# Result rows scattered to their tokens beside the expert passes, and the norm's weight and bias on GpSimd

**Profile.** How to read it: one execution, slowest core, us unless ns; L and a number is a source line. 1 busy time by engine, 2 the same in 40 slices (tenths; PEclk the granted TensorE clock), 3 DMA queues, 4 the chain that set the end, 5 groups by cost and what they waited for, 6 DMA issues and landing times.

```text
span 746.2 us, 22128 instructions
## 1 busy us (share of the span) xinstructions
PE 588.5 (79%) x7081; PEld 388.2 (52%) x7081; DVE 586.5 (79%) x1523; ACT 478.6 (64%) x1179; POOL 399.4 (54%) x625
## 2 busy tenths in 40 slices
PE   1799999999899999996135789999888998777521
PEld 0466666666566666665112466666666666443200
DVE  4688888888988788886269888888888888993296
ACT  0477667766576566673022699999999997444463
POOL 3134444444444777772776254444555553677882
PEclk9999999999999899997555699999999999777555
DMA  9999999950000000000121123333333331122141
GB/s 210 351 291 286 289 290 288 287 147 0 0 0 1 19 25 18 18 24 5 35 89 61 57 72 121 122 114 115 125 119 123 117 111 46 51 52 53 42 112 47
DMA packets 126475, 80.84 MB, mean 108 GB/s; under 512 B 10936, under 2 KB 117312, under 8 KB 126400
## 3 DMA queue, kind: packets, MB, share of 16 engines
q1 hardware_dynamic: 121264, 70.89, 31.9%
q0 software_dynamic: 5136, 9.02, 4.5%
HBM read 18.85 MB, written 49.55 MB: 92 GB/s over the span
## 4 chain that ended last, share of the span: by engine, by line
PE 26%; DVE 22%; ACT 18%; issue 17%; POOL 12%; DVEq 2%; DMA 1%; SPq 1%; ACTq 0%; POOLq 0%
POOL experts_sb L572 8%; PE m_ps L1098 4%; ACT rot L739 4%; DVE mneg L1212 3%; ACT pexp L741 3%; PE p_ps L1052 3%; ACT vd L741 3%; PE e_ps L1110 2%; PE e_ps L900 2%; ACT vd L664 2%; DVE rot L1254 2%; ACT early L717 2%; PE m_ps L886 2%; PE p_ps L1075 2%; DVE rot L1256 1%
## 5 line engine op out<-in xcount | busy, mean ns | idle before, releaser
L1212 DVE TENSOR_REDUCE mneg<-m_ps 128x4 bf16<-128x512 f32 x128 | 84.7, 683 | 15.9 <-PE m_ps L886 15.6
L623 ACT ACTIVATE pexp<-e_ps 128x512 f32<-128x512 f32 x128 | 73.2, 600 | 36.0 <-PE e_ps L919 33.5
L572 POOL DMA_INDIRECT experts_sb<-ybuf,slots x64 | 64.0, 1000 | 28.3 <-issue 19.0
L1098 PE MATMUL m_ps<-xs,wb 128*128 128x512 f16 x276 | 75.4, 383 | 2.1 <-ACT xs L749 2.1
L509 POOL DMA_INDIRECT xbuf<-x,slots x64 | 64.2, 1004 | 16.9 <-issue 15.5
L1061 PE MATMUL yq_ps<-kv,tri_sb 128*128 128x360 f32 x128 | 51.9, 534 | 13.5 <-DVE pr L1466 10.7
L517 POOL COPY xn_all<-early 128x128 f32<-128x128 f32 (+1 forms) x32 | 12.9, 402 | 89.9 <-DVE early L1222 89.8
L900 PE MATMUL e_ps<-early 128*128 128x256 bf16 x256 | 51.2, 281 | 4.8 <-DVE early L1297 3.9
L936 PE MATMUL yq_ps<-pexp,vd 128*32 128x128 f32 x512 | 51.1, 291 | 0.2
L566 POOL TENSOR_TENSOR pexp<-rot,pexp 128x512 f16<-128x512 f32 x24 | 27.3, 1157 | 41.2 <-DVE kv L1441 25.8
L916 PE MATMUL e_ps<-qt,early 32*64 32x128 f16 x512 | 45.6, 225 | 0.0
(11 more groups left out here) (221 smaller groups left out, 1965.2 us busy)
## 6 DMA issues: line engine op xcount, KB each, us to landing
xbuf<-zero_sb SPq DMA_DIRECT2D x71, 256.0 KB, 4.0
ybuf<-zero_sb SPq DMA_DIRECT2D x71, 256.0 KB, 3.6
wb<-experts_sb SPq DMA_DIRECT2D x46, 256.0 KB, 2.3
xs<-xbuf SPq DMA_DIRECT2D x23, 256.0 KB, 2.7
ybuf<-vd SPq DMA_DIRECT2D x23, 256.0 KB, 2.2
experts_sb<-in_experts_w SPq DMA_DIRECT2D x8, 512.0 KB, 7.4
x_all<-in_x SPq DMA_DIRECT2D x8, 256.0 KB, 5.4
xbuf<-x,slots POOLq DMA_INDIRECT x64, 2.3
```

The source lines that it names most:

```text
L572: nc.gpsimd.indirect_dma_start(yg[:, n, k, b * C:b * C + C], None, ybuf, bass.IndirectOffsetOnAxis(ap=slots[:, k, B * n + b:B * n + b + 1] ...
L623: nc.scalar.activation(pexp[:, j, :, :], e_ps[j % 2][:, :, :], ACT.Exp, scale=float(D) ** -0.5).then_inc(exp_ready.sem, 1)
L1098: last = nc.tensor.matmul(u_ps[f % 2], wb1[:, i % 2, f, a, :], xg16[:, i % 2, b, :], start=k == 0, stop=k == len(PARTS) - 1)
L1212: nc.vector.tensor_reduce(mneg[:, n.batch, j // 2, (j % 2) * NG:(j % 2) * NG + NG], m_ps[j % 2][:, :, :], AX.X, ALU.max, negate=True).then ...
```

**Timings so far.**

| what | value |
| --- | --- |
| median of 3 runs | 746.97 us (742.71 to 748.08) |
| the profiled execution (its span) | 746.2 us |
| busy: PE, VectorE, ScalarE, GpSimd | 588.5, 586.5, 478.6, 399.4 us |
| busy in the passes, 500 to 600 us: PE, VectorE, ScalarE, GpSimd | 90.4, 83.5, 92.8, 50.5 us |
| granted PE clock, 500 to 600 us, and 690 to 747 us | 1.00 and 0.50 |
| 64 indirect gathers (L572), mean of one | 1000 ns, one every 1.25 us |
| GpSimd's low part of a hidden block (L566), mean of one | 1156 to 1159 ns, four a pass |
| last group's tail: sum into the rows 0.70, statistics 4 x 0.281 and 4 x 0.153, deviation 0.69 and 1.50, one 128x512 step of VectorE 0.69 | us |
| indirect gathers run | 638.6 to 726.5 us |

**Task.**

```python
def _L1_ffn_ref(hidden_states, router_w, router_b, w1, b1, w2, b2, ln_w, ln_b):
    ...
    logits = flat @ router_w.T + router_b
    topk_vals, topk_idx = jax.lax.top_k(logits, TOP_K)          # 2 of 8 experts
    topk_w = jax.nn.softmax(topk_vals, axis=-1)
    for e in range(n_exp):
        cw = jnp.sum(jnp.where(topk_idx == e, topk_w, 0.0), axis=-1)
        y = jax.nn.gelu(flat @ w1[e].T + b1[e], approximate=False)
        y = y @ w2[e].T + b2[e]
        out = out + y * cw[:, None]
    out = out.reshape(b, s, h) + hidden_states
    return _layernorm(out, ln_w, ln_b)
...
xn = _layernorm(x, axis=-1)
s = _L1_attn_ref(xn, L1_attn_W_in, L1_attn_W_out)       # Chebyshev attention
g = _silu(_L1_ffn_ref(xn, ...))
x = x + s * g
```

**Change tried.** Each of a token's two row copies now carries a number in the same row of `xbuf`, one word ahead of or behind the 128 words of data, that says where its result belongs. VectorE takes the smaller of the two words (`destinations`), the other being the filler. The store to `ybuf` by SyncE is gone; GpSimd scatters the four blocks of each pass to the token-ordered buffer `ytok` by indirect transfers, three a pass beside the low parts and the rest after them. The 64 gathers become eight plain loads of 512 KB. Rows are loaded into three buffers instead of two, results kept in seven instead of two. The zero fill of `ybuf` is gone. In the tail, weight and bias of the norm move from VectorE to GpSimd, the rounds become one per group, and three groups may be in work at a time. All weighting and summing of groups comes after the attention's last tile.

```diff
+ROW = C + 2
+RING = 7
+LOADS = 3
+PER_STEP = 3
...
             def load_rows(i):
 
-                after(sp, s_rows_transposed, i - 1)
+                after(sp, s_rows_transposed, i - LOADS + 1)
+                after(sp, s_dest, i - LOADS + 1)
                 place = sp.value_load(owner[0:1, 1, i:i + 1], min_val=0, max_val=BLOCKS - 1)
-                sp.dma_start(xin[:, i % 2, :, :], xbuf[bass.ds(place * SLOT, SLOT), :].rearrange("(k p) c -> p k c", p=P)).then_inc(s_rows_in[i % 2], 16)
-
-            def store(i):
-
-                sp.wait_ge(s_y_copied, i + 1)
...
+                sp.dma_start(xin[i % LOADS], xbuf[bass.ds(place * SLOT, SLOT), :].rearrange("(p k) c -> p k c", k=BLK)).then_inc(s_rows_in[i % LOADS], 16)
+
+            def fetch(n):
+
+                sp.dma_start(yg[:, n, :, :].rearrange("p k c -> p (k c)"),
+                             ytok[0:2 * B * T, :].rearrange("(p n r) c -> p n (r c)", p=P, n=TAUS)[:, n, :]).then_inc(s_gathered[n], 16)
...
                     load_rows(i + 3)
                 if 0 <= i < PASSES - 2:
                     load_up(i + 2)
-                if 0 < i <= PASSES:
-                    store(i - 1)
                 if 0 <= i < PASSES - 2:
                     load_down(i + 2)
+            for i in range(RING):
+                sp.wait_ge(s_rows_out[i], 16 * BLK * len(range(i, PASSES, RING)))
+            for n in range(TAUS):
+                fetch(n)
...
+            def scatter(j):
+
+                i, k = j // BLK, j % BLK
+                if k == 0:
+                    pool.wait_ge(s_dest, i + 1)
+                    pool.wait_ge(s_y_copied, i + 1)
+                nc.gpsimd.indirect_dma_start(ytok, bass.IndirectOffsetOnAxis(ap=dest[:, i, k:k + 1], axis=0), ysb[:, i % RING, k, :], None,
+                                             bounds_check=2 * B * T - 1, oob_is_err=False).then_inc(s_rows_out[i % RING], 16)
...
+            def affine(n):
+
+                y = y2[n % DEEP]
+                pool.wait_ge(s_normed, B * (n + 1))
+                nc.gpsimd.tensor_tensor(y, y, lnw_sb[:, :].unsqueeze(1).to_broadcast([P, B, C]), ALU.mult).then_inc(s_affine, 1)
+                pool.wait_ge(s_affine, 2 * n + 1)
+                nc.gpsimd.tensor_tensor(y, y, lnb_sb[:, :].unsqueeze(1).to_broadcast([P, B, C]), ALU.add).then_inc(s_affine, 1)
...
             for i in range(PASSES):
-                low_parts(i)
...
+                pool.wait_ge(s_keys, keys_steps(i + LEAD) + 4)
+                for f in range(FB):
+                    low_part(i, f)
+                    if i >= 2 and f < PER_STEP:
+                        scatter(sent_back)
+                        sent_back += 1
+            for j in range(sent_back, BLK * PASSES):
+                scatter(j)
+            for n in range(TAUS):
+                deviation(n)
+                if n:
+                    affine(n - 1)
+            affine(TAUS - 1)
...
+            def destinations(i):
+
+                at = xin[i % LOADS]
+                dve.wait_ge(s_rows_in[i % LOADS], 16 * (i // LOADS + 1))
+                nc.vector.tensor_tensor(dest[:, i, :], at[:, :, 0], at[:, :, ROW - 1], ALU.min).then_inc(s_dest, 1)
+
...
                     clip(c + AHEAD)
                 if c == 0:
                     weights_of_two()
+                if 0 <= c - LEAD < PASSES:
+                    destinations(c - LEAD)
...
+            for n in range(TAUS + 2):
+                if n < TAUS:
+                    spread(n)
+                if n >= 2:
+                    product(n - 2)
+                if n < TAUS:
+                    centre(n)
+                if n >= 2:
+                    gate(n - 2)
```

More of the change, by code:

```diff
@@ L9 @@
 BF16 = mybir.dt.bfloat16
+I32 = mybir.dt.int32
 ALU = mybir.AluOpType
@@ L52 @@
 BLOCKS = PASSES - 1 + E * E - 2 * B * T // SLOT + 1
-GATE = 4
-ROUNDS = [(0, 5), (5, 6), (6, 7), (7, 8)]
+DEEP = 3
 BANKS = 3
@@ L122, in carries @@
     return c - c // TAUS
-def round_of(n):
-    return sum(lo <= n for lo, _ in ROUNDS)
 def halves(ap):
@@ L146, in program @@
 def program(nc, x, proj_w, ffn_w, alpha, bias0, out_w, rope, eye, win_max, win_exp, pair_sel,
[L147 removed]
+            router_w, router_b, cheb_w, cheb_out_w, tri, descend, earlier, slot_tab, dest_ids, experts_w, b1, b2, ln_w, ln_b, out):
     ctx = ExitStack()
@@ L237, in program @@
         slots = sb("slots", [P, 2, NT], mybir.dt.int32)
-        x16 = sb("x16", [P, NT, 2 * C], F16)
-        zero_sb = sb("zero_sb", [P, 2 * C], F16)
+        x32 = sb("x32", [P, NT, ROW])
+        ids_sb = sb("ids_sb", [P, 2, NT])
+        dest = sb("dest", [P, PASSES, BLK], I32)
+        zero_sb = sb("zero_sb", [P, ROW])
         wb1 = sb("wb1", [P, 2, FB, 2, P], F16)
@@ L272, in program @@
         cheb = early1[:, :].rearrange("p (m j w) -> p j m w", m=5, j=ORD)
-        xin, xg16 = (xs[:, 2 * i:2 * i + 2, :, :, :].rearrange("p b h s d -> p (b h s d)") for i in range(2))
-        xin = xin.rearrange("p (i k c) -> p i k c", i=2, k=BLK)
+        xg16 = xs[:, 2:4, :, :, :].rearrange("p b h s d -> p (b h s d)")
+        rooms = [xs[:, 0:2, :, :, :].rearrange("p b h s d -> p (b h s d)").bitcast(F32),
+                 vd[:, :, :, :, :].rearrange("p a b i w -> p (a b i w)")[:, FB * B * P:],
+                 x32[:, :, :].rearrange("p t c -> p (t c)")[:, RING * BLK * C:]]
+        xin = [room[:, 0:BLK * ROW].rearrange("p (k c) -> p k c", k=BLK) for room in rooms]
         xg16 = xg16.rearrange("p (i s t) -> p i s t", i=2, s=2)
-        ysb = vd[:, :, :, :, :].rearrange("p a b i w -> p (a b i w)")[:, FB * B * P:FB * B * P + 2 * BLK * C].rearrange("p (i k c) -> p i k c", i=2, k=BLK)
+        ysb = x32[:, :, :].rearrange("p t c -> p (t c)")[:, 0:RING * BLK * C].rearrange("p (i k c) -> p i k c", i=RING, k=BLK)
+        x16 = x32[:, :, :].bitcast(F16)
         s1_all = xn1t_all
@@ L280, in program @@
                vd[:, :, :, :, :].rearrange("p a b i w -> p (a b i w)")[:, 0:FB * B * P]]
+        cwt = [hid[n // 4][0:E, (n % 4) * B * P:(n % 4 + 1) * B * P].rearrange("e (b c) -> e b c", b=B) for n in range(TAUS)]
         hid = [a.bitcast(F16).rearrange("p (s f t) -> p s f t", s=2, f=FB) for a in hid]
@@ L284, in program @@
         w16 = experts_sb[:, :, :].bitcast(F16).rearrange("p k (s c) -> p k s c", s=2)
-        res1, e3 = (gel[i].rearrange("p (b c) -> p b c", b=B) for i in range(2))
-        res, y2, e2 = [res0, res1], [y2, y3], [e2, e3]
+        res1, e3, y4, e4 = (gel[i].rearrange("p (b c) -> p b c", b=B) for i in range(4))
+        res4 = wb1[:, 0, :, :, :].rearrange("p f s c -> p (f s c)").bitcast(F32).rearrange("p (b c) -> p b c", b=B)
+        res, y2, e2 = [res0, res1, res4], [y2, y3, y4], [e2, e3, e4]
         yg = experts_sb[:, :, :].rearrange("p (n k b) c -> p n k (b c)", k=2, b=B)
@@ L295, in program @@
         count_ps = yq_ps[:, 0, 2 * P:4 * P]
-        xbuf = nc.dram_tensor("xbuf", (BLOCKS * SLOT, 2 * C), F16, kind="Internal").ap()
-        ybuf = nc.dram_tensor("ybuf", (BLOCKS * SLOT, C), F32, kind="Internal").ap()
-        s_out = [sem(f"s_out{i}") for i in range(2)]
+        xbuf = nc.dram_tensor("xbuf", (BLOCKS * SLOT, ROW), F32, kind="Internal").ap()
+        ytok = nc.dram_tensor("ytok", (2 * B * T + 1, C), F32, kind="Internal").ap()
+        s_out = [sem(f"s_out{i}") for i in range(DEEP)]
+        s_ids = sem("s_ids")
+        s_dest = sem("s_dest")
+        s_affine = sem("s_affine")
         s_late_weights = sem("s_late_weights")
@@ L311, in program @@
         s_scattered = sem("s_scattered")
-        s_gathered = [[sem(f"s_gathered{n}_{k}") for k in range(2)] for n in range(TAUS)]
+        s_gathered = [sem(f"s_gathered{n}") for n in range(TAUS)]
         s_up_in = [sem(f"s_up_in{i}") for i in range(2)]
         s_down_in = [sem(f"s_down_in{i}") for i in range(2)]
-        s_rows_in = [sem(f"s_rows_in{i}") for i in range(2)]
-        s_rows_out = [sem(f"s_rows_out{i}") for i in range(2)]
+        s_rows_in = [sem(f"s_rows_in{i}") for i in range(LOADS)]
+        s_rows_out = [sem(f"s_rows_out{i}") for i in range(RING)]
         s_x = [sem(f"s_x{i}") for i in range(3)]
@@ L433, in _ @@
             sp.wait_ge(s_cleared, 1)
[L434 to L437, removed]
+            for i in range(BLOCKS):
+                sp.dma_start(xbuf[SLOT * i:SLOT * i + SLOT, :].rearrange("(p k) c -> p k c", k=BLK),
+                             zero_sb[:, :].unsqueeze(1).to_broadcast([P, BLK, ROW])).then_inc(s_zeroed, 16)
             def load_up(i):
@@ L478, in _ @@
                     load_up(i + 2)
-                if 0 < i <= PASSES:
-                    store(i - 1)
                 if 0 <= i < PASSES - 2:
                     load_down(i + 2)
+            for i in range(RING):
+                sp.wait_ge(s_rows_out[i], 16 * BLK * len(range(i, PASSES, RING)))
+            for n in range(TAUS):
+                fetch(n)
             for n in range(TAUS):
                 sp.wait_ge(s_result, n + 1)
```

(133 more changed lines are left out.)

24 lines of the change are left out of this document (5 added, 19 removed).

**After the run.** Run time went up by 16.0%.

The changed kernel takes 863.79 us (861.92 to 865.11, four runs) against 744.84 us for the kernel before in the same comparison: a ratio of 1.160, 95% interval 1.155 to 1.165. The profiled execution took 861.5 us against 746.2 us.

What follows compares the result with a forecast made beforehand. The prediction took the passes to be bound by weights' loads waiting behind the destinations: 12.2 to 12.5 us a period instead of 9.10, twenty times. Sum: 747 + 64 - 8 (tail) = 803 us, between 782 and 822.

Steps and rivals of the forecast that it cites:

- this loop: In the passes: clip, destinations, rows' load, weights' load and next up matmul follow each other, in twenty iterations; 62 to 68 us more.
- The loop's length, 12.2 to 12.5 us: Period of a pass with the new wait, against 9.10 us before: 3.1 to 3.4 us more.
- the 7.9 us: Within an iteration: clip and destinations end about 7.9 us after the first up matmul, with a slightly shorter path through ScalarE.
- the fall of the clock: PE in the new gaps: a falling clock would take the time above the sum of 803 us; no size given.
- the estimate left 1.5 us: End of an iteration: projection starts 6.4 us after the first up matmul, clip and destinations end at about 7.9 us.
- The way from the destinations to the next up matmul: SyncE's loads: 0.8 us for the rows' load, 1.1 us until the weights' load, 2.3 to 2.6 us until landed.
- the landing: End of the loads in each period: 2.3 to 2.6 us until up weights and bias have landed.
- The terms as written: Period of the passes: 7.9 us to the destinations' end, then 0.8, 1.1 and 2.3 to 2.6 us, given as 12.2 to 12.5.
- That the scatters fit into GpSimd's idle time: In the passes: the three scatters of a pass fit into GpSimd's idle time; no time was added for them.
- The tail, 8 us gained: Behind the attention: the gathers' waiting until 729.4 us vanishes; end at 738 us instead of 746 us.
- seven rounds of 6.6 us: Tail of eight groups: some 9 us to fill, seven rounds (spread 2.5, deviation 2.2, centre 0.3, gate 1.5), 9 us to drain.

**Why the prediction was right in its direction and too low in its size.**

The main cause of the measured outcome is the order of waits in front of the weights' load. The rows' load of pass `i + 3` waits for the destinations of pass `i`, which VectorE takes at the very end of its iteration; SyncE issues the up weights of pass `i + 2` only after it, and PE's next iteration starts with the matmuls that read them. PE waited 20 times, 83.8 us in all, for the bias load that ends this chain. With the destinations taken at the start of the iteration and nothing else changed, the kernel took 757.9 us instead of 863.8 us; with nothing but a wait of the rows' load for VectorE's clip at the end of the iteration added to the kernel before, 851.2 us (one run) instead of 747.1 us. With the up weights loaded ahead of the rows in the changed kernel, it took 781.2 us (one run).

- **That this loop would form, and that the kernel would be slower: right.** The prediction read from the instruction order that the projection, the clip, the destinations, two loads and the first up matmul of the next iteration would follow each other, 20 times. The trace shows the chain in this order, and the first two runs above confirm it from both sides.

- **The loop's length, 12.2 to 12.5 us: too short for the kernel as it is, 15.4 us measured over 19 periods.** The step that failed is the 7.9 us from an iteration's first up matmul to the end of its destinations. It was taken from durations at the full PE clock, and the fall of the clock was named only as something that could come on top, so it stood in the sum with nothing. In the changed kernel the granted clock is 0.84 between 440 and 600 us against 1.00 before. PE is idle for 3.8 to 6.5 us in each iteration, and behind it the up matmuls take 1.44 us instead of 0.81 us and the sums 2.61 us instead of 1.37 us. From the first up matmul to the end of the destinations are 9.8 to 11.2 us, 10.6 us on average of the 20 iterations. With 14 extra matmuls in the gap, which keep the clock at 1.00 and whose result is thrown away, this way was 8.3 us, the period 13.1 us, and the kernel took 820.7 us (one run): 43 us less for more work. That is the larger part of the 61 us between the 803 us predicted and the 863.8 us measured. The Trainium skill, "TensorE: Matmul & The Clock Gate", "What's actually happening", puts it that "the default state is throttled, and activity releases the throttle"; the two kernels, with and without work in the gap, agree.

- **The remaining 18 us (803 to 820.7): terms that were mis-sized.** At the full clock, with the extra matmuls, the period of 13.1 us is 0.6 to 0.9 us above the estimate, 12 to 18 us over 20 iterations. The way from the first up matmul to the end of the destinations was 8.3 us instead of 7.9 us: from the projection on it took 2.06 us where the estimate left 1.5 us. The way from the destinations to the next up matmul was put at 4.2 to 4.5 us and took 4.5 to 5.0 us; what was too small in it is the landing, put at 2.3 to 2.6 us, while in the changed kernel PE starts 2.9 us behind the weights' issue on average, as the bias load is issued 0.64 us later still. (The terms as written, 7.9, 0.8, 1.1 and 2.3 to 2.6 us, add up to 12.1 to 12.4 us and not to 12.2 to 12.5 us.) The destinations took 0.46 us and ended 0.03 us behind the end of a GpSimd operation that had begun before them (585.76 against 585.73 us); with no GpSimd operation beside them (430.81 us) they took 0.15 us.

- **That the scatters fit into GpSimd's idle time: right only because PE waits.** As soon as the loads are early again, they cost. With the destinations first the period was 10.05 us instead of 9.10 us and VectorE was busy for 155.8 of 160 us; with the scatters of the first 16 passes left out as well, it was 9.10 us and 737.8 us instead of 757.9 us. A scatter or gather alone does no harm to VectorE: a two-operand step of VectorE kept its 0.29 us beside the gathers of the kernel before and, 22 times, beside a scatter. But each scatter of 0.99 us pushes GpSimd's next tensor operation later, and there the step of 0.17 us took 1.17 us and the destinations 1.35 us, both ending together with GpSimd's operation. The Trainium skill, "SBUF — State Buffer", "SBUF: two separate sides", states that a VectorE operation in a 2-port mode, or with two inputs in SBUF against a GpSimd operation that reads SBUF, and the GpSimd operation take a shared pair of ports as an exclusive lock for the whole instruction, and that the one that starts first gets it. The 0.17 us step agrees with it, as it starts 0.04 us behind GpSimd's operation, and so do the three such meetings in the kernel before (1.12 us each). The order of starts does not fit everywhere: the destinations' row starts 0.15 us ahead of GpSimd's operation, and six steps started 0.5 to 0.7 us ahead of it, beside the scatter in front of it, and yet all ended with it.

- **The tail, 8 us gained, from 9 us to fill, seven rounds of 6.6 us and 9 us to drain: right in size, in part by luck.** From the attention's last step to the end the kernel took 72.6 us before and 65.8 us after, 6.8 us less. But the seven rounds took 43.0 us instead of 46.2 us (two of 3.4 and 4.4 us, five of 7.04 us), and what is before and behind them took 22.8 us instead of 18 us; the two errors nearly cancel. The last scatter ended at 789.7 us, 6.0 us ahead of the end of the attention's last step.

What stays open: the passes begin 5.3 us earlier after the change (411.7 against 417.0 us), but the kernel before with the one wait added, whose code is the same up to there, begins them at 412.3 us, so this need not come from the change. With the wait alone the period was 14.5 us on average against 15.4 us in the changed kernel. Of that 0.9 us, 0.4 us is the destinations' step behind the clip and 0.1 us the way through the loads. The other 0.4 us lies between the first up matmul and the projection: this stretch took 8.6 to 9.1 us in 11 of 20 iterations of the changed kernel and in 5 of 20 with the wait alone, and 7.5 to 8.0 us in the rest. Why it is long more often is not shown.

**What to carry to other kernels.**

When a transfer gets a new wait, list what stands behind it in the same engine's order: the wait is paid by the most urgent of those, not by the transfer itself. A small instruction that releases a buffer belongs as early in its engine's order as its inputs allow; here its place alone was worth 106 us of 864. And once a new gap appears in front of PE, take the matmuls behind it at the lower clock level, and ask of work added to GpSimd what it pushes later, not only how busy it makes the engine.

**What the runs showed of the hardware that was not expected.**

- Gaps of 3.8 to 5.1 us in PE's work, one in each iteration of about 15 us, came with a granted clock of 0.84 on average between 440 and 600 us. With the same gaps filled with throw-away matmuls the clock was 1.00, and so it was with the destinations taken first, where PE's waits for the bias load were 1.6 us at most.
- A short step of VectorE can last as long as the GpSimd operation beside it: one of 128x16 elements took 0.17 us alone and mostly 1.10 to 1.22 us beside a 128x512 tensor operation of GpSimd. Beside an indirect transfer of GpSimd a two-operand step of 128x128 elements kept its 0.29 us, 22 times in one kernel; only six short steps that began 0.5 to 0.7 us ahead of a 128x512 operation queued behind the transfer waited until its end (1.82 and 1.85 us).
